# Reordering the first stage of a gated linear recurrence plus mixture-of-experts kernel on all engines

### Which function is being tuned?

```python
# stage 1: attention replacement, after a layer norm of x
xh = x @ W_in + b_in
gate_x = sigmoid(block_diag_linear(xh, W_gx, b_gx))
gate_a = sigmoid(block_diag_linear(xh, W_ga, b_ga))
log_a_re = -8.0 * gate_a * softplus(a_real)
log_a_im = a_imag * gate_a
a = exp(complex(log_a_re, log_a_im))
xr, xi = split(xh, 2)
xc = sqrt(1.0 - a * a) * complex(xr, xi) * gate_x
h = linear_scan(a, xc)                      # h[t] = a[t] h[t-1] + xc[t]
out = concat(h.real, h.imag) @ W_out + b_out
x = x + layernorm(out)
# stage 2: router with top 6 of 64, softmax, then for 8 experts
xe = x + w @ mask_up_W.T                    # w: 8 weights of the expert's group
gate = silu(fused_linear(xe, gate_W, gate_qa, gate_qb, gate_scale, w))
up = fused_linear(xe, up_W, up_qa, up_qb, up_scale, w)
y += scalar * fused_linear(gate * up, down_W, down_qa, down_qb, down_scale, w)
# a shared expert is added, then a layer norm and the residual
```

### Which lines change?

The orders of all engines in stage 1 are rearranged. The arctangents of slabs 0 and 1 stand ahead of their amplitudes, which go into a set with exponential and tanh; the gates of slab 2 go into the two banks of the transposes (`gate_ps`); `th` has two buffers; the amplitude sums of slabs 2 and 3 follow each other and no longer stand behind `mask_mm(2)`; the product of gate and amplitude is a step of its own. The low part of each mask is made in PSUM by a TensorE product with a negated shifted identity (`shift_off`), so GpSimd has no part in it, and the masks 2 to 7 run in pairs on ScalarE after the last sines. The load of the first x is in two halves, GpSimd's memsets come first, and TensorE has 14 matmuls of constant data ahead of its first work.

```diff
         tg = [tile(acts, 2), tile(acts, 3)]
-        th = tile(acts, 4)
+        th = [tile(acts, 4), tile(acts, 5)]
         step = [tile(acts, 7), tile(acts, 8)]
...
         quarter, less_half, decays = (late[:, 512 * 26 + P * j:512 * 26 + P * (j + 1)] for j in range(3))
-        mask_t = [tile(late, 15)[:, 0:2 * P], late[:, 512 * 19 - REST:512 * 19]]
         mask_raw = [tile(late, 20 + i) for i in range(NMASK)]
...
+        def gate_ps(i, gate):
+            return bank_y[1 - gate] if i == 2 else (gx_ps, ga_ps)[gate][:, :]
+
+        def mask_rows(n, first, end):
+            return [slice(o + first, o + end) for o in (0, 64)[:2 - n % 2]]
+
         def shared_bank(s, up):
...
-            load_x(0)
+            for h in range(2):
+                two = slice(2 * h, 2 * h + 2)
+                sp.dma_start(x_in[0][:, two, :], xv[0][:, two, :]).then_inc((x_half, x_loaded[0])[h], 16)
             sp.dma_start(w_in_t, A["w_in_t"]).then_inc(first_in, 16)
...
-                pe.wait_ge(xt_ready, i + 1)
+                pe.wait_ge(xt_ready, SLABS if i == 2 else i + 1)
                 for gate in which:
-                    o, full, read = ((gx_ps, gx_full, tg_ready), (ga_ps, ga_full, th_ready))[gate]
-                    wait(pe, read, i)
-                    if i == 2:
+                    o, full, read = gate_ps(i, gate), (gx_full, ga_full)[gate], (tg_ready, th_ready)[gate]
+                    if i == 1:
+                        pe.wait_ge(read, 1)
+                    if i == 3:
                         pe.wait_ge(amp_ready, 1 if gate else 2)
                     for k in range(KH):
-                        last = mm(o[:, :], wg[:, k, gate, :], xt[i % 2][:, k, :], k == 0, k == KH - 1)
+                        last = mm(o, wg[:, k, gate, :], xt[i % 2][:, k, :], k == 0, k == KH - 1)
                     last.then_inc(full, 1)
...
                 pe.wait_ge((th_ready, tg_ready)[q], i + 2 - q)
-                pe.wait_ge(root_ready, i + 1)
+                pe.wait_ge(mod_log, i + 1)
                 pe.wait_ge(logs_ready, i + 1)
...
                     pe.wait_ge(mask_in, 16)
-                pe.wait_ge(xt_ready, SLABS)
-                wait(pe, mask_done, n - 1)
+                if n < 2:
+                    pe.wait_ge((th_ready, tg_ready)[n], 3)
+                else:
+                    pe.wait_ge(mask_done, n - 1)
                 p, rest = divmod(n, 2)
...
                 last.then_inc(mask_full, 1)
+
+            def mask_rest_mm(n):
+
+                pe.wait_ge(mask_high, n + 1)
+                for rows in mask_rows(n, 0, 64):
+                    highs_ = mask_of(n, rows).bitcast(F32)
+                    last = mm(bank_y[n % 2][rows, 0:highs_.shape[-1]], shift_off[rows, :], highs_, False, True)
+                last.then_inc(mask_left, 1)
...
+            pe.wait_ge(idle_set, 1)
+            stay_busy(14)
             pe.wait_ge(ident_in, 16)
...
             turn_in(1)
+            pe.wait_ge(bias_ready, 1)
+            gates(1, (1,))
             gates(0, (0,))
-            pe.wait_ge(bias_ready, 1)
-            gates(1)
             hidden_rows(0)
+            gates(1, (0,))
+            turn_in(2)
             hidden_rows(1)
-            turn_in(2)
+            turn_in(3)
             amp_sum(0)
             amp_sum(1)
-            turn_in(3)
             gates(2)
             gates(3)
             for n in range(2):
                 mask_mm(n)
             hidden_rows(2)
-            mask_mm(2)
             amp_sum(2)
+            amp_sum(3)
             hidden_rows(3)
-            amp_sum(3)
-            for n in range(3, 2 * PAIRS):
-                mask_mm(n)
+            for n in range(0, 2 * PAIRS, 2):
+                mask_rest_mm(n)
+                mask_rest_mm(n + 1)
+                if n + 2 < 2 * PAIRS:
+                    mask_mm(n + 2)
+                    mask_mm(n + 3)
             pe.wait_ge(later_in, 16 * 6)
             out_bias()
-            pe.wait_ge(idle_set, 1)
             pe.wait_ge(amp_ready, SLABS)
...
             def x_stats(i):
+                if i == 0:
+                    dve.wait_ge(x_half, 16)
+                    for s in range(2):
+                        dve.bn_stats(bn1[:, s, :], x_in[0][:, s, :])
                 dve.wait_ge(x_loaded[i % 2], 16 * (i // 2 + 1))
-                norm_stats(bn1, mv1, [x_in[i % 2][:, s, :] for s in range(SUB)], var1)
+                norm_stats(bn1, mv1, [x_in[i % 2][:, s, :] for s in range(SUB)], var1, 2 if i == 0 else 0)
...
-            def factors(i):
+            def gated_amplitude(i):
                 dve.wait_ge(amp_ready, i + 1)
                 dve.wait_ge(tg_ready, i + 1)
-                link(stt(out=amp[i % 2], in0=tg[i % 2], scalar=1.0, in1=amp[i % 2], op0=ALU.add, op1=ALU.mult))
+                stt(out=amp[i % 2], in0=tg[i % 2], scalar=1.0, in1=amp[i % 2], op0=ALU.add, op1=ALU.mult).then_inc(gated, 1)
+
+            def factors(i):
+
+                dve.wait_ge(gated, i + 1)
                 dve.wait_ge(waves_ready, i + 1)
...
             ln1(0)
+            dve.wait_ge(prep_l, 1)
+            link(tt(prep[:, 2:3], prep[:, 2:3], prep[:, 3:4], ALU.add))
+            for dst, by in ((decay, 4.0), (less_decay, -4.0)):
+                last = ts(dst[:], prep[:, 2:3], by, None, ALU.mult)
+            last.then_inc(prep_done, 1)
             x_stats(1)
             dve.wait_ge(bias_full, 1)
             for gate, b_ in ((1, b_ga), (0, b_gx)):
                 last = ts(half_b[:, gate:gate + 1], bank_d[:, gate:gate + 1], b_[:, 0:1], 0.5, ALU.add, ALU.mult)
             last.then_inc(bias_ready, 1)
             ln1(1)
-            dve.wait_ge(prep_l, 1)
-            link(tt(prep[:, 2:3], prep[:, 2:3], prep[:, 3:4], ALU.add))
-            for dst, by in ((decay, 4.0), (less_decay, -4.0)):
-                last = ts(dst[:], prep[:, 2:3], by, None, ALU.mult)
-            last.then_inc(prep_done, 1)
             dve.wait_ge(prep_done, 1)
-            for i in (0, 1):
-                gate_sums(i)
-                step_turns(i)
-                next_after(i)
+            gate_sums(0)
+            step_turns(0)
+            next_after(0)
             x_stats(2)
+            gate_sums(1)
+            step_turns(1)
+            next_after(1)
+            ln1(2)
             scaled_cos(0)
+            x_stats(3)
             scaled_cos(1)
-            ln1(2)
             squared_modulus(0)
+            ln1(3)
             squared_modulus(1)
             half_step(0)
-            x_stats(3)
             root_sum(0)
             root_sum(1)
             half_step(1)
-            ln1(3)
             tangent(0)
             tangent(1)
             phases(0)
             phases(1)
+            gated_amplitude(0)
+            gated_amplitude(1)
             gate_sums(2)
             step_turns(2)
-            factors(0)
-            sums(0)
             gate_sums(3)
             step_turns(3)
             scaled_cos(2)
+            factors(0)
             scaled_cos(3)
+            sums(0)
+            squared_modulus(2)
             factors(1)
-            squared_modulus(2)
             squared_modulus(3)
             sums(1)
+            half_step(2)
             root_sum(2)
-            half_step(2)
+            half_step(3)
             root_sum(3)
-            half_step(3)
             tangent(2)
             tangent(3)
+            gated_amplitude(2)
+            gated_amplitude(3)
             phases(2)
...
                 act.wait_ge(ga_full, i + 1)
-                wait(act, sums_ready, i)
-                wait(act, step_turned, i)
-                wait(act, tanh_ready, i)
-                fn(th, ga_ps[:, :], ACT.Tanh, bias=half_b[:, 1:2], scale=0.5).then_inc(th_ready, 1)
+                wait(act, sums_ready, i - 1)
+                fn(th[i % 2], gate_ps(i, 1), ACT.Tanh, bias=half_b[:, 1:2], scale=0.5).then_inc(th_ready, 1)
             def step_turns(i):
                 act.wait_ge(th_ready, i + 1)
                 wait(act, turns_added, i - 1)
-                fn(step[i % 2], th, ACT.Identity, scale=half_turns[:, 0:1], bias=half_turns[:, 0:1]).then_inc(step_turned, 1)
+                fn(step[i % 2], th[i % 2], ACT.Identity, scale=half_turns[:, 0:1], bias=half_turns[:, 0:1]).then_inc(step_turned, 1)
             def input_gate(i):
                 act.wait_ge(gx_full, i + 1)
-                wait(act, factored, i - 1)
-                fn(tg[i % 2], gx_ps[:, :], ACT.Tanh, bias=half_b[:, 0:1], scale=0.5).then_inc(tg_ready, 1)
+                wait(act, gated, i - 1)
+                fn(tg[i % 2], gate_ps(i, 0), ACT.Tanh, bias=half_b[:, 0:1], scale=0.5).then_inc(tg_ready, 1)
             def decay_tanh(i):
                 act.wait_ge(th_ready, i + 1)
                 wait(act, amp_full, i - 1)
-                fn(tanh_a[i % 2], th, ACT.Tanh, bias=decay[:, 0:1], scale=decay[:, 0:1]).then_inc(tanh_ready, 1)
+                fn(tanh_a[i % 2], th[i % 2], ACT.Tanh, bias=decay[:, 0:1], scale=decay[:, 0:1]).then_inc(tanh_ready, 1)
```

(150 more changed lines are left out.)

### Where does the old version spend its time?

One profiled execution on the slowest core, in us unless ns is written; L12 is line 12 of the kernel. 1 busy time (PEld: TensorE's weight loads), 2 busy tenths in 40 slices (PEclk: granted clock), 3 DMA queues, 4 the chain that ended last, 5 costly groups with the idle time before them and its releaser, 6 DMA issues. The chain is left out here.

```text
span 271.0 us, 2996 instructions; the slowest of 8 cores (266.9 to 271.0 us)
## 1 busy us (share of the span) xinstructions
PE 214.9 (79%) x981; PEld 135.5 (50%) x981; DVE 144.1 (53%) x333; ACT 138.8 (51%) x239; POOL 113.1 (42%) x115
## 2 busy tenths in 40 slices
PE   0779959769009664599789989999999999999990
PEld 0725424325004253445254656768566856776780
DVE  0584885498680089999967750461234113313235
ACT  1325997867881397653237939254633354302200
POOL 1150120000002042699865738399645866520412
PEclk9999887979856957959997999999999999999996
DMA  5937300004002005232412400733206020000002
GB/s 143 294 125 184 130 0 0 4 0 128 17 0 77 0 0 146 68 80 70 128 44 72 131 0 7 243 91 114 92 14 191 2 92 0 2 0 0 0 4 77
DMA packets 13762, 18.77 MB, mean 69 GB/s; under 512 B 2225, under 2 KB 10034, under 8 KB 13746
## 3 DMA queue, kind: packets, MB, share of 16 engines
q1 hardware_dynamic: 13026, 18.44, 23.0%
q10 hardware_dynamic: 720, 0.13, 0.3%
HBM read 18.04 MB, written 0.52 MB: 69 GB/s over the span
## 5 line engine op out<-in xcount | busy, mean ns | idle before, releaser
L395 PE MATMUL bank_yy<-late 128*64 128x128 f32 (+2 forms) x96 | 15.5, 397 | 23.7 <-issue 18.6
L1607 POOL TENSOR_TENSOR hid_lo<-tmp,hid_hi 128x512 fp32r<-128x512 f32 (+1 forms) x15 | 20.5, 1374 | 28.3 <-ACT hid_hi L1256 28.2
L1081 DVE TENSOR_TENSOR tmp<-tmp,bank_r 128x512 f32<-128x512 f32 (+1 forms) x12 | 8.2, 686 | 36.8 <-ACT tmp L1256 28.7
L395 PEld LDWEIGHTS bank_yy<-late 128*64 128x64 f32 x96 | 11.9, 184 | 28.3 <-issue 27.6
L1607 POOL TENSOR_TENSOR mask_main<-late,mask_main 16x256 fp32r<-16x256 f32 x8 | 7.2, 895 | 41.9 <-ACT mask_main L1256 41.7
L1256 ACT ACTIVATE hid_hi<-tmp 128x512 fp32r<-128x512 f32 (+1 forms) x15 | 9.3, 632 | 26.1 <-DVE tmp L1089 26.1
L1607 POOL TENSOR_TENSOR raw<-raw,gu_hi 128x512 f32<-128x512 f32 (+1 forms) x16 | 20.4, 1296 | 1.4 <-ACT gu_hi L1256 1.4
L1607 POOL TENSOR_TENSOR var_eps<-mv,powers 128x2 f32<-128x2 f32 (+1 forms) x10 | 3.7, 371 | 38.3 <-DVE mv L833 38.3
L1256 ACT ACTIVATE acts<-acts 128x512 f32<-128x512 f32 x32 | 18.5, 619 | 0.8 <-DVE acts L882 0.5
L395 PE MATMUL bank_u<-idle_w 128*128 128x512 f16 x57 | 16.7, 440 | 2.3 <-POOL rs L1607 2.3
L1260 ACT ACT_TABLE_LOAD x11 | 14.1, 1283 | 3.5 <-issue 3.3
(11 more groups left out here) (333 smaller groups left out, 672.3 us busy)
## 6 DMA issues: line engine op xcount, KB each, us to landing
late<-in_x SPq DMA_DIRECT2D x4, 512.0 KB, 6.8
late<-in_w_gu SPq DMA_DIRECT2D x8, 256.0 KB, 3.7
raw<-in_w_gu SPq DMA_DIRECT2D x8, 256.0 KB, 2.8
late<-in_w_gu SPq DMA_DIRECT2D x8, 224.0 KB, 3.6
raw<-in_w_gu SPq DMA_DIRECT2D x8, 224.0 KB, 2.6
raw<-in_w_down SPq DMA_DIRECT2D x4, 256.0 KB, 2.9
raw<-in_w_qb SPq DMA_DIRECT2D x4, 224.0 KB, 2.7
raw<-in_s_qb SPq DMA_DIRECT2D x4, 224.0 KB, 2.9
```

The source lines that it names most:

```text
L395: return nc.tensor.matmul(out, lhs, rhs, start=start, stop=stop, skip_group_check=True)
L1081: tt(t[0:m, :], t[0:m, :], bank_r[0:m, :], ALU.mult).then_inc(srep_taken, 1)
L1607: return nc.gpsimd.tensor_tensor(out, a, b_, op)
```

### How fast was the old version?

| | us |
|---|---|
| median of 3 runs | 273.6 (272.94 to 276.15) |
| profiled execution, its own time | 272.93 |
| its span, slowest of 8 cores | 271.0 (cores 266.9 to 271.0) |
| busy PE / DVE / ACT / POOL | 214.9 / 144.1 / 138.8 / 113.1 |
| granted TensorE clock, mean of the cores | 0.91 to 0.93 |

### What did the forecast say?

The prediction took the first stage's instruction order, not any engine's work, as the bound. About 17 us won up to the scan less 5 us taken back before out_mm gave 12 us: 261.5 us, range 255 to 268.

### Faster or slower?

New time over old: 0.952, so faster.

The kernel after takes 261.55 us (median of 4 runs, 259.87 to 264.01) against 273.75 us of the kernel before on the same chip: a ratio of 0.952, 95% interval 0.943 to 0.961. The span of the slowest core went from 271.0 to 258.8 us, by 12.2 us. ScalarE was busy for 139.1 us in place of 138.8 us and TensorE for 219.0 us in place of 214.9 us; what changed is how long they stand. VectorE's busy time fell from 144.1 to 135.3 us and GpSimd's from 113.1 to 99.7 us.

What follows compares the result with a forecast made beforehand.

Steps and rivals of the forecast that it cites:

- The main cause of the gain: First stage: instruction order is the bound; amplitude sums of slabs 2 and 3 stand behind mask_mm(2), which TensorE awaits 13.48 us.
- 10.30 us of waits: ScalarE's idle time before the amplitudes of slabs 2 and 3, 5.84 + 4.46 us, predicted to go.
- the scan start 15 to 19 us earlier: End of the first stage: all its savings together, less one more table load, bring the scan forward by 15 to 19 us.
- 4 to 6 us of it be taken back before out_mm: Between scan and out_mm: masks 2 to 7, output bias and idle matmuls now end last and cost 4 to 6 us.
- the first pair 2 to 4 us: First pair of slabs: arctangents no longer wait for amplitudes, saving 2 to 4 us.
- the quicker start would be lost again: Start: layer norm takes 1.38 us, not 3.50, without GpSimd's memsets; largely lost to two more layer norms before the first cosines.
- The added table load (1.28 us): First stage: one more table load was predicted to cost 1.28 us.
- 1.5 us of copies: ScalarE's copies of mask 0 in front of the amplitudes, about 1.5 us, predicted to leave the path.
- 2.5 us were forecast: VectorE before the scan: some 2.5 us of work stretched while GpSimd subtracts masks was predicted to go.
- masks, bias and idle matmuls would now end last: In front of out_mm: masks 2 to 7, then bias (2.41 us) and idle matmuls (up to 6.50 us), no longer covered by the scan.
- The masks were given about 16 us: After the last sines: masks 2 to 7 need about 16 us of round trips between ScalarE and TensorE.
- let the second stage follow one to one: Behind out_mm: GpSimd's weight splits start earlier as well, so the second stage follows; no separate size given.

### Why was the prediction right, and which of its terms were off?

**The time.** 261.5 us was forecast, in a range of 255 to 268 us, and 261.55 us was measured. The main cause of the gain was named and is shown: on TensorE, which takes its work in order, the amplitude sums of slabs 2 and 3 stood behind a mask product that waited 13.48 us for ScalarE, and ScalarE waited 5.84 + 4.46 us for the sums. ScalarE's timeline in the kernel before shows the copy that ended the 13.48 us, at 81.53 us; the mask product started at 81.62 us:

```profile
80.76 0.77 ACT L1256 ACTIVATE mask_main<-bank_yy 48x256 fp32r<-48x256 f32 x2
```

TensorE's timeline there shows what else stood ahead of the second sum (the last row):

```profile
87.16 1.88 PE L395 MATMUL bank_g<-late,w_in 128*128 128x512 f32 x4
88.88 1.88 PE L395 MATMUL bank_d<-late,w_in 128*128 128x512 f32 x4
90.59 1.88 PE L395 MATMUL bank_r<-acts,late 128*128 128x512 f32 x4
```

Moving these sums ahead in the kernel before, and nothing else, took it from 272.98 to 265.19 us: 7.8 us, where the whole change gave 12.2 us. That is the main cause, with one thing that the prediction didn't name: only the first sum was held by the mask product alone. 3.4 us of the wait of 4.46 us were the eight matmuls of hidden_rows(3) in the first two rows, and how the 7.8 us divide between the two was not tried. Of the 10.30 us of waits the move took away 8.2 us. TensorE, idle for 6.50 us before the first sum, ran its first four matmuls in 3.75 us (1.88 us in the kernel after), and waits of 1.11 and 1.03 us stayed.

**The terms of the sum were less good than the sum.** The prediction let the scan start 15 to 19 us earlier, about 17, and let 4 to 6 us of it be taken back before out_mm, the product that opens the second stage. Its own terms add up to 15.0 to 17.0 us only (10.30 + 1.5 + 2 to 4 + 2.5 - 1.28), so the upper end had no term behind it. Measured were 20.1 us and 10.3 us (20.11 - 9.78), and then 2.4 us returned behind out_mm. So 3.1 us more were won, 5.3 us more were taken back, and 2.4 us came that had no term. These misses cancelled, and the time hit so closely by luck.

**Up to the scan.** The 20.1 us are made up as follows.
- 2.25 us by the first arctangent. The prediction gave the first pair 2 to 4 us and held that the quicker start would be lost again; it was: the table load ahead of the first pair's logarithms moved from 36.61 to 38.78 us, although the first gate's tanh moved from 19.31 to 18.48 us.
- 2.85 us between there and the second pair's logarithms. This term was left out. In the kernel before, ScalarE waited 2.17 and 2.15 us for VectorE's factors before it could overwrite a gate's tanh; in the kernel after the product of gate and amplitude is taken off first and releases it, and both waits are gone. The added table load (1.28 us) is paid from that.
- 10.75 us between the logarithms and the second pair's arctangents (23.52 us before, 12.77 us after). The prediction had 10.30 us of waits and 1.5 us of copies; new waits for VectorE of 0.24, 0.51 and 1.43 us came in, and an old one of 0.81 us went.
- 4.26 us from the first phases to the scan (20.26 us before, 16.00 us after), where 2.5 us were forecast. About 1.5 us is the two products of gate and amplitude, which took 0.68 and 0.84 us and now stand ahead of the phases; the rest is work no longer stretched beside GpSimd, as in 0.43 for 1.24 us. With the masks' low parts put back on GpSimd the same stretch took 17.26 us.

**From the scan to out_mm.** The prediction said that masks, bias and idle matmuls would now end last, and they do: out_mm's data were ready at 102.43 us and it started at 114.13 us. The step that failed is the size of what that takes back, given as 4 to 6 us and measured as 10.3 us. The masks were given about 16 us; from the last sine to the end of the last copy of mask 7 they take 86.6 to 105.3 us, 18.7 us. The bias (2.38 us) and the idle matmuls (6.53 us) were sized right. What was missed is that four buffers for the masks' weights hold only two masks, so the weights of masks 6 and 7 are asked for when masks 4 and 5 are done. TensorE waited 2.35 us for those of mask 7 and then ran slowly (3.17 us for a product that takes 1.72 us elsewhere in the trace), the subtraction of mask 6 stood behind it, and ScalarE waited 4.75 us. With six buffers in place of four the last six masks took 11.7 in place of 15.5 us and out_mm started at 109.62 us, where the unchanged kernel after, run beside it, had 112.75 us; the time fell from 260.3 to about 255.8 us. So the masks' chain, 18.7 us in place of 16 us, makes up 2.7 us of the 5.3 us that were missed. Most of the rest is that the scan came 3.1 us earlier than forecast, which leaves more to be taken back by a chain that doesn't hang on it. With the last six masks left out the kernel took 251.83 us and out_mm started at 103.41 us, when VectorE was done.

**Behind out_mm.** The prediction let the second stage follow one to one. It gained 1.7 us more up to the shared expert's first product (17.23 us for 18.91 us) and 0.7 us more from there to the end. Three causes are seen in the traces, not tested: the second product of out_mm followed the first after 2.15 us in place of 2.60 us, as its data too were long ready, two of GpSimd's small operations for the norms took 0.19 us in place of 0.65 us, and the shared expert's first products ran at full speed (0.58 us) where the kernel before had run some of them at half (0.99 us).

**What was no cause.** Subtracting the masks' low parts on TensorE made no difference that can be measured: with them back on GpSimd the kernel took 258.38 us, a ratio to the kernel before of 0.945 (0.940 to 0.951), against 0.952 (0.943 to 0.961) of the whole change. How the other 4.4 us, beyond those of the moved sums, divide among the other parts was not tried part by part.

### What carries over to other kernels?

Where an engine takes its work in order, look for a long idle time whose next instruction is not the urgent one: what stands behind that instruction pays for a wait that isn't its own. Price the new path as well as the old one: when a chain is moved up, list what has been hidden under it (here copies, loads with too few buffers, idle matmuls meant to fill a gap) and compare when the data are ready with when their user starts. Idle matmuls in front of urgent work are filler only as long as that work is late; here taking 16 of them away let out_mm start 6.2 us earlier and the stage after it 4.45 us earlier, the rest being lost to slower matmuls right behind.

### What did the runs show of the hardware?

TensorE's speed after an idle time set the size of several terms. The amplitude sum of slab 2 is the first of the two sums that were moved, and hidden_rows(2) makes the rows `xh` of that slab. These are the granted clock and the busy times by stretch (columns: start and end, length, busy time and count of TensorE, its weight loads, VectorE, ScalarE and GpSimd, granted clock, DMA share, GB/s), of the kernel before:

```profile
74.00:78.00 4.00, 0.00 (x0) 0.00 (x0) 3.66 (x9) 3.13 (x6) 0.00 (x0) 0.50 0.00 0
82.00:86.00 4.00, 4.00 (x12) 1.73 (x9) 0.00 (x0) 0.00 (x0) 1.05 (x2) 0.56 0.34 94
```

The same view of the kernel after:

```profile
66.00:70.00 4.00, 4.00 (x6) 1.66 (x7) 3.96 (x9) 3.97 (x7) 0.00 (x0) 0.59 0.00 0
70.00:74.00 4.00, 4.00 (x10) 1.71 (x9) 3.93 (x10) 2.68 (x5) 0.00 (x0) 1.00 0.00 0
```

Before, TensorE is idle, the granted clock is at 0.50 (1.2 of 2.4 GHz), and it is still near that when the amplitude sum of slab 2 begins: its first four matmuls take 2.94 us. After, hidden_rows(2) runs ahead of the sums, is slow itself (5.44 us for eight matmuls that took 3.70 us in the kernel before) and brings the clock up, so the same four take 1.88 us. In the run with only the sums moved they came first after 6.50 us of idle time and took 3.75 us; so work that isn't urgent, put ahead of urgent work, did what idle matmuls are put there for. The Trainium skill, "TensorE: Matmul & The Clock Gate", section "Part 1: The HAM clock gate", says that the clock passes at half rate when the engine has been idle and at full rate when it has been busy; by these rows the trace agrees.

Several products of VectorE on two operands in SBUF were stretched when GpSimd read SBUF beside them (1.62 us for 0.68 us with the masks' low parts back on GpSimd), and operations with one of their operands in PSUM were not: in the kernel after, while GpSimd subtracts (88.49 to 92.99 us), a product of two SBUF operands takes 1.36 us and one with a PSUM operand 0.75 us, as its timeline shows.

```profile
88.61 1.36 DVE L958 TENSOR_TENSOR extra<-extra,late 128x512 f32<-128x512 f32 x1
...
91.34 0.75 DVE L984 SCALAR_TENSOR_TENSOR late<-bank_d,b_in,extra 128x512 f32<-128x512 f32 x1
```

The Trainium skill, "SBUF — State Buffer", section "Who interferes with whom", says that a VectorE instruction with two SBUF inputs contends with a GpSimd instruction that reads SBUF; these two rows agree. In these traces operations on a single operand in SBUF were stretched as well. In the kernel before the layer norm of the second slab took 3.50 in place of 1.38 us while GpSimd cleared two tiles (16.72 to 19.20 us), and the operation of L918 that started at 97.86 us took 1.24 in place of 0.43 us beside this row of GpSimd's timeline:

```profile
97.61 1.20 POOL L1607 TENSOR_TENSOR mask_rest<-late,mask_rest 16x448 fp32r<-16x448 f32 x1 [14.50 <-ACT mask_rest L1256]
```
